# The order of short and full tiles in the last fourteen positions of a fused conv and mixture-of-experts kernel

## The chip, the cores and the metric

The kernel runs on one core of one Trainium2 chip. The metric is the device time of one execution in microseconds (us), the median of several runs. Engines are written as in the profile: PE is TensorE (PEld its weight loads), DVE is VectorE, ACT is ScalarE, POOL is GpSimd, SP is SyncE. SPq and POOLq are the queues on which SP and POOL issue DMAs.

## The reference, cut to what matters

The input is x of 8 x 256 x 16 x 16. A convolution layer with gates, which the change doesn't touch, gives t, 2048 tokens of 256 channels. Then comes a layer of eight experts. Each token goes to its two best experts:

```python
def _L0_ffn_ref(x, Wg, W1, b1, W2, b2):      # 2 x 1024 tokens, D = 256, E = 8, F = 1024
    S = jax.nn.sigmoid(xt @ Wg)
    G, I = jax.lax.top_k(S, 2)
    h = jax.nn.gelu(jnp.einsum('nd,edf->enf', xt, W1) + b1[:, None, :])
    y = jnp.einsum('enf,efd->end', h, W2) + b2[:, None, :]
    combine = jnp.zeros((N, E)).at[jnp.arange(N)[:, None], I].add(G)
    return jnp.einsum('ne,end->nd', combine, y)
...
t = t + _L0_ffn_ref(_ln_t(t), Wg, W1, b1, W2, b2)
```

## The kernel before, in words

The first 110 us or so compute the convolution layer, the gates' logits and the routing. The rest is a loop over tiles of up to 128 rows (token and expert pairs), and the change acts on the order of these tiles.

**Tiles and their bounds.** There are 2048 x 2 = 4096 pairs, so whatever the routing is, 32 + 7 = 39 tiles are enough (TILES, line 53), each of one expert. Expert by expert, those with the most full tiles first, every full tile of 128 rows gets a number; the remainders of the eight experts follow, the largest first. At least FULL = 25 (line 67) tiles are full. The program doesn't know how many more are, but it knows a bound on the rows of each: 128 for tiles 0 to 31, and 112, 96, 80, 64, 48, 32, 16 for tiles 32 to 38. These bounds are ROWS (line 70), and every instruction on a tile is cut to them. In the kernel before, the position of a tile in the loop is its number, so positions 32 to 38 hold the short ones in a row.

**The table.** On DVE each pair gets a tile and a row in it. Line 1326 compares the tile of each pair with a row of forty numbers (`tiles16`, line 1322, from a constant); two matmul groups (`table`, line 834) turn the result into `idx` (the token in each row of each position) and, later, `gates`. `places` (lines 1344 to 1359) works out which expert each position has, and writes it to `texp` in line 1358. DVE then goes on with `rows_T(2)` (line 1384).

**The loop over positions.** PE's `step(n)` (line 870) interleaves two things over eight blocks f: the first layer of tile n (`first`, lines 893 to 906: 48 matmuls in all, with as many moving columns as the tile has rows), and the second layer of tile n-2 (`second`, lines 910 to 917: 16 matmuls of 512 and 256 columns whatever the tile's rows). In block f = 1 it also transposes tile n+1 (`turn`, line 848). Two steps at the end, n = 39 and 40, have a second layer alone. At its start step n waits for `xT_done` of tile n (line 881, the split rows of the tile) and for `h_done` of tile n-2 (line 930, the split hidden values).

Between the steps a tile passes these engines:
- POOL gathers its rows from memory three tiles ahead (`gather`, line 518).
- ACT copies the transposed rows (`turned_hi`, line 642), DVE subtracts to get their low part (`rows_T`, line 1361).
- After the first layer ACT does eight GELU instructions (line 676), and DVE splits the hidden values in two (`halves`, lines 1386 to 1395, instructions of lines 1392 and 1394).
- After the second layer DVE adds the bias and scales by the gate (`scaled`, lines 1397 to 1408, instructions of lines 1404 and 1407).
- POOL adds the rows to the output in memory by an indirect DMA (`add`, line 527). Each add waits for the landing of the one before (line 530), because two tiles may hold the same token. So the adds stand in a chain, in order of position.
- SP loads the two biases of a tile (`biases`, line 402), two positions ahead.

DVE's order in its iteration n is fixed (lines 1410 to 1426): `halves(n-1)`, `rows_T(n+1)`, splits of weights while there are any, `scaled(n-2)`. The weights of the last expert are due by position 22 (FIRST, line 68).

Of the kernel before, what the change touches and what calls it, by code (L numbers as in the profile page):

```python
# [27 lines left out]
ALU = mybir.AluOpType  # L28
# [8 lines left out]
P = 128  # L37
# [3 lines left out]
NBLK = NTOK // P  # L41
# [8 lines left out]
E, F, TOP_K = 8, 1024, 2  # L50
DC, FC = C // P, F // P
SLOTS_MOST = NTOK * TOP_K
TILES = SLOTS_MOST // P + E - 1
TCOL = TILES + 1
# [12 lines left out]
FULL = SLOTS_MOST // P - (E - 1)  # L67
FIRST = [-(-FULL * p // E) for p in range(E)]
MADE_FIRST = -(-SLOTS_MOST // P // E)
ROWS = [P] * (SLOTS_MOST // P) + [P * (E - m) // E for m in range(1, E)]  # L70
QUARTERS = 4
NQ = E * QUARTERS
QF = F * DC // 2
# [16 lines left out]
def _columns(widths):  # L90
    at, out = 0, {}
    for name, n in widths:
        out[name] = slice(at, at + n)
        at += n
    return out, at
# [5 lines left out]
C16, NC16 = _columns([("ident", P), ("earlier", P), ("ones", P), ("bias", P), ("iota", P), ("tiles", TCOL)])  # L101
# [5 lines left out]
def build(nc, x_tok, const, const16, params, w1, w2, b2, out):  # L107
    with ExitStack() as ctx:
        def sb(name, shape, dt=F32):
            return ctx.enter_context(nc.sbuf_tensor(name, shape, dt))  # L110

        def sem(name):
            return ctx.enter_context(nc.semaphore(name))
# [27 lines left out]
        c16 = sb("c16", [P, NC16], F16)  # L141
# [19 lines left out]
        def place(n, at, size):  # L161

            return wt[:, n * EXPERT + at:n * EXPERT + at + size]
# [2 lines left out]
        wgc = turner[:, :, P:P + E]  # L166
        zlg = place(1, 2 * HALVES * (P + E), 2 * NBLK * E).bitcast(F32).rearrange("p (k e) -> p k e", e=E)
        hot = place(3, 0, 2 * NBLK * P).rearrange("p (q r) -> p q r", r=P)
        xn = place(2, 0, EXPERT).bitcast(F32).rearrange("p (k n) -> p k n", n=C)

        eq = view(1152, NBLK * E).rearrange("p (k e) -> p k e", e=E)
# [57 lines left out]
        texpc = sb("texpc", [P, TCOL])  # L229
        texp = sb("texp", [P, TCOL], I32)  # L230
# [10 lines left out]
        def h_ps(s):  # L241
            return ps[:, 1 + 2 * s:3 + 2 * s, :].rearrange("p b n -> p (b n)")
# [61 lines left out]
        logit_done = sem("logit_done")  # L304
        sigl_done = sem("sigl_done")
        sel_done = sem("sel_done")
        prefix_mm = sem("prefix_mm")
        pay_done = sem("pay_done")
        hot_done = sem("hot_done")
        table_mm = sem("table_mm")  # L310
        table_done = sem("table_done")
# [37 lines left out]
        def cut(t, n):  # L349

            return t.rearrange("p (f r) -> p f r", r=P)[:, :, 0:ROWS[n]]

# [97 lines left out]
        def _(pool):  # L450
            nc.gpsimd.memset(xln_pad[:, :, 0:PAD:PAD - 1, :], 0.0)
            nc.gpsimd.memset(xln_pad[:, :, 1:1 + H, 0:PAD:PAD - 1], 0.0).then_inc(pad_zero, 1)
            nc.gpsimd.memset(zrow, 0.0).then_inc(spare_zero, 1)
            nc.gpsimd.memset(minus_half[:, :], -0.5)
            g = nc.gpsimd
            pool.wait_ge(cst_in, 16)
            g.tensor_copy(turner[:, :, 0:P], cc("ident").unsqueeze(1).broadcast_to([P, HALVES, P])).then_inc(turner_set, 1)
# [35 lines left out]
            for u in range(NT // 2):  # L493
# [4 lines left out]
                for s in range(2):  # L498
                    t = 2 * u + s
# [18 lines left out]
            def gather(i):  # L518
                g = i % UNROLL
                if i >= UNROLL:  # L520
                    pool.wait_ge(xT_mm, i - (UNROLL - 1))
                nc.gpsimd.indirect_dma_start(  # L522
                    out=xg[0:ROWS[i], g, :], out_offset=None, in_=xn_rows,
                    in_offset=bass.IndirectOffsetOnAxis(ap=idx[0:ROWS[i], i:i + 1].bitcast(U32), axis=0),
                ).then_inc(g_in[g], 16)

            def add(i):

                if i > 0:
                    pool.wait_ge(add_out, 16 * i)  # L530
                pool.wait_ge(y_done, i + 1)
                nc.gpsimd.indirect_dma_start(  # L532
                    out=out, out_offset=bass.IndirectOffsetOnAxis(ap=idx[0:ROWS[i], i:i + 1].bitcast(U32), axis=0),
                    in_=yb[0:ROWS[i], i % 2, :], in_offset=None, compute_op=ALU.add).then_inc(add_out, 16)

# [10 lines left out]
        def _(act):  # L546
# [116 lines left out]
            for n in range(TILES):  # L663
# [11 lines left out]
                for f in range(FC):  # L675
                    a = nc.scalar.activation(hid[:, s, f * P:f * P + ROWS[n]], h_ps(s)[:, f * P:f * P + ROWS[n]],  # L676
                                             ACT.Gelu_apprx_tanh, bias=b1t[:, n % NBIAS, f:f + 1],
# [281 lines left out]
        def _(dve):  # L959
            v = nc.vector  # L960
            steps = [0]

            def link(ins):

                steps[0] += 1
                ins.then_inc(dve_step, 1)
                dve.wait_ge(dve_step, steps[0])
# [199 lines left out]
            for t in range(NT):  # L1167
                ins = v.bn_aggr(gmv[:, t, :], gbn6[:, t, :])
# [150 lines left out]
            link(v.scalar_tensor_tensor(out=minus_row, in0=near, scalar=MULTIPLES, in1=psum_pick[:, 0],  # L1319
                                        op0=ALU.subtract, op1=ALU.subtract))  # L1320
            dve.wait_ge(c16_in, 16)
            iota16, tiles16 = c16[:, C16["iota"]], c16[:, C16["tiles"]]
            over_tiles = lambda x, n: x.unsqueeze(2).broadcast_to([P, n, TCOL])
            flat = lambda x: x.rearrange("p a k -> p (a k)")
            link(v.tensor_scalar(place16[:, 0], minus_row, -1.0, None, ALU.mult))
# [18 lines left out]
            def places():  # L1344


                tiles = cc("tiles").unsqueeze(2).broadcast_to([P, TCOL, E])
                by_tile = lambda x: x.unsqueeze(1).broadcast_to([P, TCOL, E])
                v.scalar_tensor_tensor(out=end, in0=start, scalar=1.0 / P, in1=full, op0=ALU.mult, op1=ALU.add)
                v.tensor_tensor(out=at_last, in0=behind, in1=full, op=ALU.add)  # L1350
                link(v.tensor_reduce(out=nth, in_=ahead, axis=AX_X, op=ALU.add))
                v.tensor_scalar(nth, nth, -float(E), None, ALU.add)
                v.tensor_tensor(out=texpf[:, :, :], in0=tiles, in1=by_tile(end), op=ALU.is_ge)
                link(v.tensor_tensor(out=texpl, in0=tiles, in1=by_tile(at_last), op=ALU.is_equal))
                link(v.tensor_tensor(out=texpl, in0=texpl, in1=by_tile(nth), op=ALU.mult))
                link(v.tensor_tensor(out=texpf[:, :, :], in0=texpf[:, :, :], in1=texpl, op=ALU.add))
                link(v.tensor_reduce(out=texpc[:, :], in_=texpf[:, :, :], axis=AX_X, op=ALU.add))
                v.tensor_scalar(texp[:, MADE_FIRST:TCOL], texpc[:, MADE_FIRST:TCOL], float(E - 1), None, ALU.min)\
                    .then_inc(table_done, 1)

            def rows_T(n):
                dve.wait_ge(xThi_done, n + 1)
# [10 lines left out]
            for h in range(QUARTERS_FIRST - 1):  # L1373
# [7 lines left out]
            link(v.scalar_tensor_tensor(out=place16[:, 3], in0=psum_pick[:, 1], scalar=GS, in1=place16[:, 2],  # L1381
                                        op0=ALU.mult, op1=ALU.subtract))
            places()
            rows_T(2)

# [119 lines left out]
```

## Time and profile before

| what | value |
|---|---|
| median of 3 runs | 338.26 us (337.83 to 339.22) |
| the profiled execution's own time | 339.53 us |
| its span, from the first to the last instruction | 337.6 us |
| PE busy | 302.4 us, 90% of the span |
| DVE busy | 249.6 us, 74% |
| ACT busy | 179.6 us, 53% |
| POOL busy | 157.1 us, 47% |
| mean granted TensorE clock | 0.952 |

The busy shares are means over stages with different limits. Times within the span are counted from its start. A duration in the profile can overlap the next instruction's start, so the pace of a sequence is read from starts.

### The profile page before, as it was taken

To read this page: it belongs to the slowest core of one execution; us is meant where nothing else is said; L and a number is where in the kernel's file an instruction comes from. 1 tells how busy PE (TensorE), PEld (TensorE's weight loads), DVE (VectorE), ACT (ScalarE), POOL (GpSimd) and SP (SyncE) were. 2 spreads that over 40 slices of the span, in tenths; PEclk is the share of its full clock that TensorE was granted. 3 is DMA by queue.
4 is the path that set the end of the run, shared out by engine and by line. 5 is a ranking of instruction groups with operands and counts; after the bars stand their busy time and mean duration, and the time that the engine had idled before them with its cause. 6 is when DMAs were issued, how large, how long until landed. Compare 5 with 4: busy or idle time off the path is not lost.

```text
span 337.6 us, 8684 instructions
## 1 busy us (share of the span) xinstructions
PE 302.4 (90%) x3050; PEld 228.4 (68%) x3050; DVE 249.6 (74%) x596; ACT 179.6 (53%) x507; POOL 157.1 (47%) x162
## 2 busy tenths in 40 slices
PE   7999999999412898999999999999999999999960
PEld 7787534567311496888888888888888888877730
DVE  4898796779899699878888888888756464665430
ACT  4557484625816175676666767676444535354310
POOL 2315912456410822664745474757545363544331
PEclk9999999999855799999999999999999999999995
DMA  7500000011578384878687778674353433334310
GB/s 220 173 2 1 2 0 1 0 63 67 190 235 241 80 277 150 206 201 213 188 206 194 214 183 232 160 199 73 76 84 65 81 66 69 70 53 60 55 17 2
DMA packets 36361, 39.41 MB, mean 117 GB/s; under 512 B 8448, under 2 KB 32992, under 8 KB 36320
## 3 DMA queue, kind: packets, MB, share of 16 engines
q1 hardware_dynamic: 29344, 29.56, 29.5%
q0 software_dynamic: 6976, 9.31, 16.1%
q8 instruction: 25, 0.41, 0.5%
q14 instruction: 16, 0.13, 0.1%
HBM read 29.74 MB, written 9.11 MB: 115 GB/s over the span
## 4 chain that ended last, share of the span: by engine, by line
PE 73%; DVE 13%; DMA 8%; issue 2%; ACT 0%; POOLq 0%; SPq 0%; POOL 0%
PE ps L914 16%; PE ps L899 8%; PE ps L903 8%; PE ps L901 8%; PE ps L915 8%; DMA out<-fb,idx 7%; PE ps L758 6%; PE ps L739 4%; PE ps L853 2%; PE ps L767 2%; PE ps L771 2%; PE ps L774 2%; PE ps L847 2%; DMA cst<-const 2%; PE ps L711 1%
## 5 line engine op out<-in xcount | busy, mean ns | idle before, releaser
L676 ACT ACTIVATE fb<-ps,b1t 128x128 f32<-128x128 f32 (+7 forms) x312 | 81.7, 373 | 82.7 <-issue 81.0
L914 PE MATMUL ps<-wt,fb 128*128 x312 | 117.0, 379 | 0.0
L899 PE MATMUL ps<-fb,wt 128*128 128x128 f16 (+7 forms) x624 | 114.3, 214 | 2.6 <-DVE fb L1364 2.6
L903 PE MATMUL ps<-fb,wt 128*128 128x128 f16 (+7 forms) x624 | 114.3, 214 | 0.0
L901 PE MATMUL ps<-fb,wt 128*128 128x128 f16 (+7 forms) x624 | 114.2, 214 | 0.0
L532 POOL DMA_INDIRECT out<-fb,idx x39 | 64.3, 1649 | 93.7 <-DVE s2c L1407 54.8
L915 PE MATMUL ps<-wt,fb 128*128 x312 | 85.0, 272 | 0.0
L899 PEld LDWEIGHTS ps<-fb,wt 128*128 x624 | 61.0, 98 | 32.9 <-issue 3.1
L901 PEld LDWEIGHTS ps<-fb,wt 128*128 x624 | 60.4, 98 | 3.3
L522 POOL DMA_INDIRECT fb<-xn_rows,idx x39 | 50.3, 1291 | 25.3 <-DVE idx L1342 12.8
L903 PEld LDWEIGHTS ps<-fb,wt 128*128 x624 | 60.4, 98 | 0.0
L1394 DVE SCALAR_TENSOR_TENSOR fb<-fb 128x1024 f16<-128x1024 f32 (+7 forms) x39 | 44.2, 1133 | 1.3
L1392 DVE TENSOR_SCALAR fb<-fb 128x1024 f16<-128x1024 f32 (+7 forms) x39 | 25.3, 647 | 26.1 <-ACT fb L676 25.4
L972 DVE SCALAR_TENSOR_TENSOR wt<-wt 128x1024 f16<-128x1024 f32 x32 | 38.1, 1216 | 0.0
L550 ACT ACTIVATE wt<-wt 128x1024 f16<-128x1024 f32 x32 | 34.1, 1100 | 5.9 <-DMA wt<-w 5.9
L1404 DVE SCALAR_TENSOR_TENSOR fb<-b2t,ps 128x256 f32<-128x256 f32 (+7 forms) x39 | 16.3, 419 | 25.9 <-PE ps L915 24.7
L914 PEld LDWEIGHTS ps<-wt,fb 128*128 128x128 f16 x312 | 30.5, 98 | 2.7
L915 PEld LDWEIGHTS ps<-wt,fb 128*128 128x128 f16 x312 | 30.5, 98 | 0.3
L758 PE MATMUL ps<-wt,fb 128*96 128x512 f32 x48 | 21.8, 599 | 0.0
L647 ACT ACTIVATE fb<-ps 128x256 f16<-128x256 f32 (+7 forms) x39 | 16.0, 411 | 10.4 <-PE ps L853 10.4
L500 POOL TENSOR_TENSOR fb<-cst,fm 128x256 f32<-128x256 f32 x16 | 10.7, 689 | 21.9 <-PE ps L774 12.9
L1407 DVE CUSTOM_DVE_ANT_0 fb<-ps,fb,gates 128x256 f32<-128x256 f32 (+7 forms) x39 | 18.8, 483 | 1.4
(208 smaller groups left out, 390.4 us busy)
## 6 DMA issues: line engine op xcount, KB each, us to landing
wt<-w SPq DMA_DIRECT2D x32, 512.0 KB, 4.2
b2t<-b SPq DMA_DIRECT2D x39, 128.0 KB, 3.4
out<-xt SPq DMA_DIRECT2D x8, 256.0 KB, 2.1
xn_rows<-wt SPq DMA_DIRECT2D x8, 256.0 KB, 3.3
xt<-x_tok SPq DMA_DIRECT2D x4, 256.0 KB, 4.7
xt<-x_tok SPq DMA_DIRECT2D x2, 512.0 KB, 7.6
b1t<-params SPq DMA_DIRECT2D x39, 4.0 KB, 2.4
fb<-xn_rows,idx POOLq DMA_INDIRECT x39, 3.7
```

What stands on the lines that cost most here:

```text
L522: nc.gpsimd.indirect_dma_start(out=xg[0:ROWS[i], g, :], out_offset=None, in_=xn_rows, in_offset=bass.IndirectOffsetOnAxis(ap=idx[0:ROWS[i] ...
L532: nc.gpsimd.indirect_dma_start(out=out, out_offset=bass.IndirectOffsetOnAxis(ap=idx[0:ROWS[i], i:i + 1].bitcast(U32), axis=0), in_=yb[0:RO ...
L550: nc.scalar.activation(quarter(h, 0), staged(h), ACT.Copy, scale=WS).then_inc(hi_done, 1)
L676: a = nc.scalar.activation(hid[:, s, f * P:f * P + ROWS[n]], h_ps(s)[:, f * P:f * P + ROWS[n]], ACT.Gelu_apprx_tanh, bias=b1t[:, n % NBIAS ...
L758: m = pe.matmul(ps[0:96, TAP_BANK[u], :], tapw[:, k, :], xln_pad[:, 2 * u:2 * u + 2, 1:1 + H, k:k + W], start=(k == 0), stop=(k == TAPS - 1))
L899: pe.matmul(dst, hi, xT[:, s, c * P:c * P + rows], start=(c == 0 and f % 4 == 0), stop=False, skip_group_check=True)
L901: pe.matmul(dst, hi, xT[:, s, (2 + c) * P:(2 + c) * P + rows], start=False, stop=False, skip_group_check=True)
L903: m = pe.matmul(dst, lo, xT[:, s, c * P:c * P + rows], start=False, stop=(c == DC - 1), skip_group_check=True)
L914: pe.matmul(y_ps(s), hhi[:, s, f * P:(f + 1) * P], w, start=(f == 0), stop=False)
L915: m = pe.matmul(y_ps(s)[:, 0:C], hlo[:, s, f * P:(f + 1) * P], hi, start=False, stop=(f == FC - 1))
L972: v.scalar_tensor_tensor(out=quarter(h, 1), in0=staged(h), scalar=WS, in1=quarter(h, 0), op0=ALU.mult, op1=ALU.subtract).then_inc(lo_done, 1)
L1394: v.scalar_tensor_tensor(out=lo, in0=full_h, scalar=HS, in1=hi, op0=ALU.mult, op1=ALU.subtract)\
```

## The change

Positions 0 to 24 hold tiles 0 to 24, as before. From position 25 on, tiles 25 to 31 (bound 128) stand at the odd positions 25, 27 ... 37, and tiles 32 to 38 (bounds 112 down to 16) at the even positions 26, 28 ... 38. The list RUNS describes this as four runs of positions (first, end, step, first tile). The bounds by tile are now BOUND, and ROWS holds them by position.

The row of tile numbers that line 1326 compares with is made on chip: POOL writes it by four iota instructions, one for each run, and DVE waits for them. `places` writes `texp` by four instructions in place of one, each moving the results of one run of tiles to their positions.

```diff
-ROWS = [P] * (SLOTS_MOST // P) + [P * (E - m) // E for m in range(1, E)]
+BOUND = [P] * (SLOTS_MOST // P) + [P * (E - m) // E for m in range(1, E)]
+RUNS = [(0, FULL, 1, 0), (FULL, TILES, 2, FULL), (FULL + 1, TILES, 2, SLOTS_MOST // P), (TILES, TCOL, 1, TILES)]
+TILE_AT = [next(t + (n - lo) // by for lo, hi, by, t in RUNS if lo <= n < hi and (n - lo) % by == 0) for n in range(TCOL)]
+ROWS = [BOUND[t] for t in TILE_AT[:TILES]]
...
+        tiles_at = place(3, 2 * NBLK * P, TCOL)
...
+        wide_set = sem("wide_set")
...
             nc.gpsimd.memset(minus_half[:, :], -0.5)
+            for lo, hi, by, t in RUNS:
+                at = tiles_at[:, lo:hi:by]
+                last_iota = nc.gpsimd.iota(at, [[1, at.shape[1]]], base=t, channel_multiplier=0,
+                                           allow_small_or_imprecise_dtypes=True)
+            last_iota.then_inc(wide_set, 1)
...
             dve.wait_ge(c16_in, 16)
-            iota16, tiles16 = c16[:, C16["iota"]], c16[:, C16["tiles"]]
+            dve.wait_ge(wide_set, 1)
+            iota16, tiles16 = c16[:, C16["iota"]], tiles_at
...
-                v.tensor_scalar(texp[:, MADE_FIRST:TCOL], texpc[:, MADE_FIRST:TCOL], float(E - 1), None, ALU.min)\
-                    .then_inc(table_done, 1)
+                for lo, hi, by, t in RUNS:
+                    first = max(lo, MADE_FIRST)
+                    n = len(range(first, hi, by))
+                    ins = v.tensor_scalar(texp[:, first:hi:by], texpc[:, t + first - lo:t + first - lo + n], float(E - 1),
+                                          None, ALU.min)
+                ins.then_inc(table_done, 1)
```

## Rows read from the trace of the kernel before

**Rows 1.** The page's chain that ended last, shares of the span by engine

```profile
PE 73%; DVE 13%; DMA 8%; issue 2%; ACT 0%; POOLq 0%; SPq 0%; POOL 0%
```

**Rows 2.** Timeline of DVE, line 1404 only: start us, us, instruction [idle before <-releaser]

```profile
284.97 0.42 DVE L1404 SCALAR_TENSOR_TENSOR fb<-b2t,ps 128x256 f32<-128x256 f32 x1 [1.28 <-PE ps L915]
...
290.46 0.42 DVE L1404 SCALAR_TENSOR_TENSOR fb<-b2t,ps 128x256 f32<-128x256 f32 x1 [1.31 <-PE ps L915]
...
295.64 0.42 DVE L1404 SCALAR_TENSOR_TENSOR fb<-b2t,ps 128x256 f32<-128x256 f32 x1 [1.03 <-PE ps L915]
...
300.50 0.42 DVE L1404 SCALAR_TENSOR_TENSOR fb<-b2t,ps 128x256 f32<-128x256 f32 x1 [1.05 <-PE ps L915]
...
305.04 0.42 DVE L1404 SCALAR_TENSOR_TENSOR fb<-b2t,ps 112x256 f32<-112x256 f32 x1 [0.99 <-PE ps L915]
...
309.26 0.42 DVE L1404 SCALAR_TENSOR_TENSOR fb<-b2t,ps 96x256 f32<-96x256 f32 x1 [1.09 <-PE ps L915]
...
313.28 0.42 DVE L1404 SCALAR_TENSOR_TENSOR fb<-b2t,ps 80x256 f32<-80x256 f32 x1 [1.23 <-PE ps L915]
...
317.30 0.41 DVE L1404 SCALAR_TENSOR_TENSOR fb<-b2t,ps 64x256 f32<-64x256 f32 x1 [1.58 <-PE ps L915]
...
321.10 0.41 DVE L1404 SCALAR_TENSOR_TENSOR fb<-b2t,ps 48x256 f32<-48x256 f32 x1 [1.77 <-PE ps L915]
...
323.70 0.41 DVE L1404 SCALAR_TENSOR_TENSOR fb<-b2t,ps 32x256 f32<-32x256 f32 x1 [0.88 <-PE ps L915]
...
326.39 0.41 DVE L1404 SCALAR_TENSOR_TENSOR fb<-b2t,ps 16x256 f32<-16x256 f32 x1 [1.77 <-PE ps L915]
```

**Rows 3.** The chain that ended last, from 296 us on: start us, us, what

```profile
302.26 4.60 DMA out<-fb,idx
...
323.23 3.04 DMA out<-fb,idx
326.27 0.27 issue
```

**Rows 4.** Timeline of POOL, the adds of line 532

```profile
292.22 1.57 POOL L532 DMA_INDIRECT out<-fb,idx  x1 [2.54 <-DVE s2c L1407]
...
326.54 1.32 POOL L532 DMA_INDIRECT out<-fb,idx  x1 [1.95 <-DMA out<-fb,idx]
329.59 1.30 POOL L532 DMA_INDIRECT out<-fb,idx  x1 [1.73 <-DMA out<-fb,idx]
```

**Rows 5.** Line 532 from 292 to 293 us, the add of a full tile

```profile
DMA to landing us min/median/max: 3.8/3.8/3.8
```

**Rows 6.** Line 532 from 329 to 330 us, the last add, 16 rows

```profile
DMA to landing us min/median/max: 2.6/2.6/2.6
```

**Rows 7.** Timeline of all engines, 289.9 to 296 us: tile 31, full, before step 33

```profile
290.19 2.17 ACT L676 ACTIVATE fb<-ps,b1t 128x128 f32<-128x128 f32 x8 [3.08 <-issue]
...
290.26 0.21 PE L899 MATMUL ps<-fb,wt 128*128 128x112 f16 x1
...
292.39 0.69 DVE L1392 TENSOR_SCALAR fb<-fb 128x1024 f16<-128x1024 f32 x1 [0.98 <-ACT fb L676]
...
293.12 1.22 DVE L1394 SCALAR_TENSOR_TENSOR fb<-fb 128x1024 f16<-128x1024 f32 x1
...
294.26 0.35 DVE L1364 TENSOR_TENSOR fb<-ps,fb 128x192 f16<-128x192 f32 x1
```

**Rows 8.** Timeline of DVE, the end of `places` and `rows_T(2)`

```profile
122.01 0.18 DVE L1358 TENSOR_SCALAR texp<-texpc 128x36 int32<-128x36 f32 x1
122.11 0.42 DVE L1364 TENSOR_TENSOR fb<-ps,fb 128x256 f16<-128x256 f32 x1
```

**Rows 9.** Timeline of PE, two starts that waited for `rows_T`

```profile
122.70 0.23 PE L899 MATMUL ps<-fb,wt 128*128 128x128 f16 x1 [0.26 <-DVE fb L1364]
...
130.81 0.22 PE L899 MATMUL ps<-fb,wt 128*128 128x128 f16 x1 [1.29 <-DVE fb L1364]
```

**Rows 10.** Timeline of POOL, the first wait for a DMA

```profile
7.90 0.40 POOL L457 COPY wt<-cst 128x256 f32<-128x256 f32 x1 [5.61 <-DMA cst<-const]
```

## The prediction

> **What bounds the kernel now.** I read the chain that ended last first. PE holds 73% of it and DMA 8% [rows 1]; in order of time, PE carries it from the wait at 130.81 [rows 9] until the second layer of tile 31 is done, and from 302.26 on it is one add after another [rows 3]. So the last 35 us have two limits side by side, and the timelines of DVE and POOL tell how far each gets.
>
> The first is PE's pace. Line 1404 starts 0.20 us after the end of a PE step (290.46 against the first matmul of step 32 at 290.26) [rows 2, 7], so its spacing is the length of the steps: 5.49 for a full tile, taken as 5.50, then 5.18, 4.86, 4.54, 4.22, 4.02, 4.02 and 3.80 for the first layer of 112, 96, 80, 64, 48, 32 and 16 rows, and 2.60 and 2.69 for the last two steps, which have a second layer alone [rows 2].
>
> The second is the chain of adds. An add can start 1.76 us after the start of its tile's line 1404 (292.22 against 290.46) [rows 2, 4], and 0.27 us after the landing of the add before [rows 3]. The last tile was ready at 326.39 + 1.76 = 328.15, but its add started at 329.59 [rows 2, 4]. The backlog at the end is 1.44 us, and that is all that better spacing of the adds alone can give back. After this start come the landing, 2.6 [rows 6], to 332.2, and 5.4 us of program end to 337.6 that I take as constant.
>
> **The change, part by part.** I write Tn for the start of PE's step n. T32 = 290.26 and T25 = 290.26 - 7 x 5.50 = 251.76.
>
> *The order, on PE.* The same columns are moved in another order, so by PE alone T38 stays at 251.76 + 7 x 5.50 + (5.18 + 4.86 + 4.54 + 4.22 + 4.02 + 4.02) = 317.10. But each short step now stands between two full tiles. In short step n DVE must split the hidden values of full tile n-1, and only then the rows of full tile n+1, for which step n+1 waits. Rows 7 show this chain behind a full tile: ACT's GELU from 290.19, DVE's split from 292.39 and 293.12, and `rows_T` at 294.26, that is 4.00 after the step's start. Of a full tile `rows_T` takes 0.42 [rows 8], and PE starts 0.17 after its end (122.11 + 0.42 = 122.53 to 122.70) [rows 8, 9]. So a short step can't be shorter than 4.00 + 0.42 + 0.17 = 4.59. The steps of 112 and 96 rows are longer anyway. Those of 80, 64, 48 and 32 rows are stretched by 0.05 + 0.37 + 0.57 + 0.57 = 1.56, and T38 becomes 318.66. In the old order a short step followed a short tile, whose split was shorter, and this didn't show.
>
> Step 38 (16 rows) has no `rows_T` behind it, but step 39 waits for the hidden values of full tile 37. The split ends 293.12 + 1.22 - 290.26 = 4.08 after the step's start [rows 7]; with 0.17 step 38 lasts 4.25 in place of 3.80. T39 = 322.91. Before it was 321.10 - 0.20 = 320.90 [rows 2], so PE ends 2.0 us later: T40 = 325.51, T41 = 328.20.
>
> *The order, on the add chain.* In the alternation the adds keep up: a full and a short one together take at most 2 x (4.60 + 0.27) = 9.74, and a pair of steps lasts 4.59 + 5.50 = 10.09. So there is no backlog until the end, and the old one is gone. But the last four adds are now full, 32 rows, full, 16 rows, in place of 64, 48, 32, 16. For the full ones I take 3.8 [rows 5], with 3.04 of a 48-row add below [rows 3] and 4.60 of the slowest late full add above [rows 3]; the 32-row add took 329.59 - 0.27 - 326.54 = 2.78 [rows 3, 4].
> - Add 35 is ready at T38 + 0.20 + 1.76 = 320.62 and lands at 324.42.
> - Add 36: its line 1404 stands behind the split of tile 37 on DVE, 318.66 + 4.08 + 1.76 = 324.50. The chain allows 324.69. It lands at 327.47.
> - Add 37 is ready at T40 + 1.96 = 327.47; the chain allows 327.74. It lands at 331.54.
> - Add 38 is ready at 330.16; the chain allows 331.81.
>
> The last add starts at 331.81 in place of 329.59: +2.22. That counts the old backlog as given back; a new one, with full adds in it, has taken its place.
>
> The Trainium skill's DMA: Bandwidth & Descriptors, section Anatomy of one DMA, gives a DMA from GpSimd some 2.0 us plus its bytes at 436 GB/s; as an estimate by that, an add of 128 rows would cost only 0.26 more than one of 16, about 2.9, and the change would add 1.4 us in all. The trace speaks against it with 3.8 beside 2.6 [rows 5, 6], though the 3.8 was measured while bias loads ran.
>
> *`places`.* Three more small instructions on DVE in front of `rows_T(2)`. Line 1358 delays the next by 0.10 (122.01 to 122.11) [rows 8], so I put down 0.09 each, 0.27. They are on the path: PE waits for `rows_T` right behind it (0.26 us) and again at 130.81 (1.29) [rows 9]. Bounds: 0 if the 1.29 were due to something else, and 3 x 0.18 = 0.54 by their durations.
>
> *The iotas and the wait.* Four small instructions on POOL, in front of an idle stretch of 5.61 us [rows 10]; they would have to take more than that to delay the copy behind them. [...]
>
> *What moves along.* The gathers (three tiles ahead on POOL), the bias loads (two ahead on SP) and `turned_hi` on ACT move with their tiles and keep their place among them. Two steps lasted 4.02 + 4.02 = 8.04 before, with no wait for loads, and last at least 10.09 now; POOL's gathers stand behind adds that wait less. I put them at nothing. All weights are in place by position 22.
>
> Sum: 2.22 + 0.27 + 0.03 = 2.5 us. The span goes from 337.6 to 340.1. The profiled execution was 339.53 by its own time, 1.9 above its span, and that is 1.27 above the median; so it becomes 342.0, and the median 338.26 + 2.5 = **340.8 us**.
>
> **The rivals.**
> 1. *A full add with nothing beside it is as quick as a short one* (3.04, as for 48 rows). Then the path is add 37's readiness: 327.47 + 3.04 + 0.27 = 330.78, +1.19, with 0.3 from DVE +1.5: 339.8. For it: at the very end no bias load or gather runs, and adds of 16 to 48 rows differ by only 0.4. Against it: Rows 5 and 6.
> 2. *The other side: the backlog goes and nothing takes its place.* If the 4.59 floor doesn't hold (T38 = 317.10) and step 38's wait hides too, the last add starts at 328.15 + 0.3 in place of 329.59: -1.1, 337.1. It needs add 37 not to matter: with T40 = 320.90 + 2.60 = 323.50, that is ready at 325.46 and has to land within 2.7 us. At 3.6 us this path would already have lost its gain (325.46 + 3.6 + 0.27 + 0.3 = 329.63). Against it: the order on DVE is fixed by the program, and the full adds of the rows took 3.8 and 4.60 [rows 3, 5].
> 3. *Full adds at the end take 4.60 each* [rows 3]. Add 35 lands at 325.22, add 36 starts at 325.49 and lands at 328.27, add 37 starts at 328.54 and lands at 333.14, add 38 starts at 333.41: +3.82, with 0.3 +4.1: 342.4. For it: the add of tile 31 itself took that. Against it: a bias load ran beside that one.
>
> **How the numbers follow.** The forecast, full adds between 3.4 and 4.2, has a chance of 0.63; rival 1 has 0.18, rival 3 0.14, rival 2 0.05. A measurement of this kernel can tell about 0.5%, 1.7 us, from no change. Faster by more than that is next to excluded, since the backlog is 1.44: 0.03. Within 0.5% lie most of rival 1, rival 2, and the low end of the forecast: 0.23. Slower by over 0.5%: 0.74. The range goes from 339.0, somewhat below rival 1 for the spread of the medians and for stretches that come out short, to 342.4, rival 3.
>
> **What would show it.** In the profile after: waits of PE's first matmul for line 1364 at the full positions 31, 33, 35 and 37, each a few tenths of a us; the spacing of line 1404 alternating 5.50 and about 4.59; no waits of adds for the landing of the one before until position 36; then three in a row, with about 3.8 to land for add 37; four instances of line 1358's successor with about 0.1 us each. The prediction is wrong if the last add starts before 329.6, if short steps last 4.0 us, or if full adds land in under 3.4 or over 4.2 us.

## The result, and the profile after

The changed kernel takes 342.11 us (four executions, 341.78 to 342.65) against 338.41 for the kernel before: 1.0101 times as long, with a 95% interval from 1.0083 to 1.0118, that is 2.8 to 4.0 us more. 340.8 was forecast, with a range from 339.0 to 342.4. The direction and the range were right, and the size, 2.5 us, came out about 1.2 too small.

Line numbers shift: 899, 914, 1364, 1392 and 1394, 1404, 1407 and 532 of before are 909, 924, 1379, 1407 and 1409, 1419, 1422 and 542 of after. Where a row of line 1419 in DVE's timeline waited for PE, it gives the start of a step, as in [rows 2]; the rows without a wait are DVE's own pace. Line 1379 is `rows_T`:

```profile
251.26 0.42 DVE L1419 SCALAR_TENSOR_TENSOR fb<-b2t,ps 128x256 f32<-128x256 f32 x1 [1.28 <-PE ps L925]
...
277.79 0.42 DVE L1419 SCALAR_TENSOR_TENSOR fb<-b2t,ps 128x256 f32<-128x256 f32 x1 [2.00 <-PE ps L925]
...
281.59 0.42 DVE L1379 TENSOR_TENSOR fb<-ps,fb 128x256 f16<-128x256 f32 x1
...
287.97 0.42 DVE L1419 SCALAR_TENSOR_TENSOR fb<-b2t,ps 128x256 f32<-128x256 f32 x1 [2.48 <-PE ps L925]
...
291.77 0.42 DVE L1379 TENSOR_TENSOR fb<-ps,fb 128x256 f16<-128x256 f32 x1
...
298.24 0.42 DVE L1419 SCALAR_TENSOR_TENSOR fb<-b2t,ps 128x256 f32<-128x256 f32 x1 [3.23 <-PE ps L925]
...
300.17 0.70 DVE L1407 TENSOR_SCALAR fb<-fb 128x1024 f16<-128x1024 f32 x1 [0.98 <-ACT fb L686]
...
302.04 0.42 DVE L1379 TENSOR_TENSOR fb<-ps,fb 128x256 f16<-128x256 f32 x1
302.37 0.40 DVE L1419 SCALAR_TENSOR_TENSOR fb<-b2t,ps 64x256 f32<-64x256 f32 x1
...
308.50 0.42 DVE L1419 SCALAR_TENSOR_TENSOR fb<-b2t,ps 128x256 f32<-128x256 f32 x1 [3.48 <-PE ps L925]
...
312.30 0.42 DVE L1379 TENSOR_TENSOR fb<-ps,fb 128x256 f16<-128x256 f32 x1
...
318.68 0.42 DVE L1419 SCALAR_TENSOR_TENSOR fb<-b2t,ps 128x256 f32<-128x256 f32 x1 [3.54 <-PE ps L925]
322.48 0.41 DVE L1419 SCALAR_TENSOR_TENSOR fb<-b2t,ps 32x256 f32<-32x256 f32 x1
```

The first row is 0.20 after the start of step 25 (T25 = 251.06), that of 318.68 is 0.20 after T38. A pair of a full and a short step lasts 10.18, 10.27, 10.26 and 10.18 us (277.79 to 287.97, to 298.24, to 308.50, to 318.68), where PE's own work on the last of them is 5.50 + 4.02 = 9.52. From T25 to T38 it is 67.42 us, against 65.34 by the lengths of before. What a reader should see beside the spacing: the row at 302.37 has no idle time in front of it. In a short step DVE still waits 0.98 us for ACT's GELUs of the full tile (until 300.17), but from there it goes without a pause through the split and the rows of the next tile to this instruction. And `rows_T` starts 4.00 after the step's start in all four stretched steps, as forecast (T32 = 287.77 to 291.77, T34 = 298.04 to 302.04, and so on).

PE's waits after 135 us. The kernel before has none there; its last is the one at 130.81 [rows 9]. The columns are the engine and line, what it waited for, and the us in total, times, longest:

```profile
PE ps L909 <- DVE fb L1379: 1.5, 3, 0.6
PE ps L924 <- DVE fb L1409: 0.3, 1, 0.3
```

And PE's timeline at those four places, with the start of step 31 ahead of them:

```profile
282.27 0.22 PE L909 MATMUL ps<-fb,wt 128*128 128x128 f16 x1
...
292.54 0.22 PE L909 MATMUL ps<-fb,wt 128*128 128x128 f16 x1 [0.39 <-DVE fb L1379]
...
302.81 0.22 PE L909 MATMUL ps<-fb,wt 128*128 128x128 f16 x1 [0.58 <-DVE fb L1379]
...
312.99 0.22 PE L909 MATMUL ps<-fb,wt 128*128 128x128 f16 x1 [0.50 <-DVE fb L1379]
...
322.70 0.39 PE L924 MATMUL ps<-wt,fb 128*128 x1 [0.26 <-DVE fb L1409]
```

The three waits for `rows_T` are the starts of the full steps 33, 35 and 37; the last row is step 39, which waits for the split of tile 37. Step 31 was forecast to wait too. The profile counts no wait there, but PE starts 0.26 after the end of `rows_T` (281.59 + 0.42 = 282.01 to 282.27), 0.14 later than the 4.54 us of PE's own work on step 30 would have it.

The end, in the chain that ended last (start us, us, what), to be held against [rows 3], and the landing of the add that starts at 328.18, from the view of line 542:

```profile
318.68 0.43 DVE fb L1419
...
320.40 3.79 DMA out<-fb,idx
324.19 0.27 issue
324.45 3.46 DMA out<-fb,idx
327.91 0.27 issue
328.18 0.91 POOL out L542
```

```profile
DMA to landing us min/median/max: 3.7/3.7/3.7
```

These are the adds of positions 35 (full), 36 (32 rows) and 37 (full). The last add started at 332.11. Counted from line 1404 or 1419 of step 25, it started 332.11 - 251.26 = 80.85 us later in the changed kernel, and 329.59 - 251.97 = 77.62 later in the kernel before (251.97 is 290.46 less seven steps of 5.50, rounded). I call this distance the tail below. It grew by 3.2.

The span alone, 340.1 in place of 337.6, looks like the forecast 2.5 to the tenth, but that is luck: in this execution DVE's first `rows_T` of the loop came at 114.97 us, in the one of before at 115.87. The stretch in front of the loop differs by this much between executions, also of kernels with the front unchanged (114.3 to 115.9), so I compare tails and medians.

DVE's end of `places`, with four writes in one row, against [rows 8]:

```profile
120.59 0.49 DVE L1368 TENSOR_REDUCE texpc<-wt 128x40 f32<-128x320 f32 x1
121.11 0.38 DVE L1372 TENSOR_SCALAR texp<-texpc 128x21 int32<-128x21 f32 x4
121.41 0.41 DVE L1379 TENSOR_TENSOR fb<-ps,fb 128x256 f16<-128x256 f32 x1
```

From the reduce to `rows_T` it is 0.82 us, against 0.62 (121.49 to 122.11) in the kernel before: 0.20 for three more instructions.

### The profile page after: what moved, and what is told of

Read it like the earlier page. It is cut to its first block and busy times, and to the rows that moved or that the text cites. A ratio compares the mean times of both kernels' runs of the same rounds, so it can differ in the third digit from the quotient of the medians.

```text
span 340.1 us, 8691 instructions
## 1 busy us (share of the span) xinstructions
PE 302.5 (89%) x3050; PEld 228.0 (67%) x3050; DVE 250.3 (74%) x599; ACT 179.9 (53%) x507; POOL 158.2 (47%) x166
## 5 line engine op out<-in xcount | busy, mean ns | idle before, releaser
L909 PE MATMUL ps<-fb,wt 128*128 128x128 f16 (+7 forms) x624 | 114.3, 214 | 4.2 <-DVE fb L1379 4.2
L913 PE MATMUL ps<-fb,wt 128*128 128x128 f16 (+7 forms) x624 | 114.3, 214 | 0.0
L532 POOL DMA_INDIRECT fb<-xn_rows,idx x39 | 51.1, 1311 | 24.4 <-DVE idx L1353 12.8
```

Of the source, the lines that this page charges most:

```text
L532: nc.gpsimd.indirect_dma_start(out=xg[0:ROWS[i], g, :], out_offset=None, in_=xn_rows, in_offset=bass.IndirectOffsetOnAxis(ap=idx[0:ROWS[i] ...
L909: pe.matmul(dst, hi, xT[:, s, c * P:c * P + rows], start=(c == 0 and f % 4 == 0), stop=False, skip_group_check=True)
L913: m = pe.matmul(dst, lo, xT[:, s, c * P:c * P + rows], start=False, stop=(c == DC - 1), skip_group_check=True)
```

## The experiments

Theory A is that of the prediction: a floor under the short steps, set by DVE, and full adds in the chain at the end. Against it stand B (the adds are the whole loss), C (PE's lateness is the whole loss) and D (a part lies in the front). All medians stand beside those of the kernel before on the same chip.

### The old order with the new instructions

```diff
-RUNS = [(0, FULL, 1, 0), (FULL, TILES, 2, FULL), (FULL + 1, TILES, 2, SLOTS_MOST // P), (TILES, TCOL, 1, TILES)]
+RUNS = [(0, FULL, 1, 0), (FULL, FULL + 7, 1, FULL), (FULL + 7, TILES, 1, FULL + 7), (TILES, TCOL, 1, TILES)]
```

> The changed kernel with its iotas, DVE's wait and four writes of texp, but with the tiles in their old order (position = tile). Theory A (the extra instructions cost what three more small DVE instructions cost, the rest of the loss is the order): 0.2 to 0.3 us above the kernel before, 338.6 to 338.8; POOL's copy behind the iotas within 0.3 us of before. Theory D (a part of the loss comes from the front, not from the order): 339.0 or more.

Measured: 339.25 against 339.06 before; ratio 1.0012 (0.9993 to 1.0031), so -0.2 to 1.1 us. The tail is 77.85 us. The end of `places` is the same 0.82 us. The loss is in the order; D has no room for more than about 1 us and none in the trace. The iotas are hidden, as POOL's timeline of this kernel shows:

```profile
2.33 0.46 POOL L462 IOTA wt<- 128x25 f16 x4
7.29 0.40 POOL L467 COPY wt<-cst 128x256 f32<-128x256 f32 x1 [4.51 <-DMA cst<-const]
```

All four take 0.46 us together, and POOL still waits 4.51 us for the constants.

### Less of the split, and shorter adds

```diff
+                if n >= FULL and ROWS[n] == P:
+                    full_h, hi, lo = full_h[:, :, 0:16], hi[:, :, 0:16], lo[:, :, 0:16]
                 v.scalar_tensor_tensor(out=lo, in0=full_h, scalar=HS, in1=hi, op0=ALU.mult, op1=ALU.subtract)\
```

> The changed kernel; for the full tiles at positions 25 to 37 the low part of the hidden values (line 1409) is made for 16 of 128 rows only and left stale for the others, some 0.9 us less on DVE per full tile. Theory A (a floor of about 4.75 us under the short steps, set by DVE, and then the chain of adds): the floor falls below the short steps' own 4.0 to 4.2 us, no waits of PE for line 1379 are left, step 38 lasts 3.8, T38 comes 2.3 us sooner, and the time falls by 2.3 to 339.8. Theory B (the adds at the end are the whole loss): no change, 342.1. Theory C (PE's lateness is the whole loss, the adds follow): 339.4.

Measured: 339.92 against 339.06; ratio 1.0043 (1.0021 to 1.0066), 0.7 to 2.2 us above the kernel before, in place of 2.8 to 4.0. The tail is 78.72, 2.1 less than in the changed kernel. After 135 us PE has no wait for another engine left. Three rows of line 1421 (the old 1419) show the short steps at PE's own pace:

```profile
306.19 0.42 DVE L1421 SCALAR_TENSOR_TENSOR fb<-b2t,ps 128x256 f32<-128x256 f32 x1 [3.02 <-PE ps L925]
...
310.21 0.41 DVE L1421 SCALAR_TENSOR_TENSOR fb<-b2t,ps 48x256 f32<-48x256 f32 x1 [0.74 <-PE ps L925]
...
315.71 0.42 DVE L1421 SCALAR_TENSOR_TENSOR fb<-b2t,ps 128x256 f32<-128x256 f32 x1 [3.37 <-PE ps L925]
```

The step of 32 rows lasts 4.02 and the full one 5.50, and DVE now idles 0.74 us where it had no idle time. B falls: the adds of positions 35 to 37 are about as long as before (3.8, 3.3 and 3.8 to land), and yet more than half of the loss is gone.

The other half:

```diff
+                rows = 16 if i in (TILES - 4, TILES - 2) else ROWS[i]
                 nc.gpsimd.indirect_dma_start(
-                    out=out, out_offset=bass.IndirectOffsetOnAxis(ap=idx[0:ROWS[i], i:i + 1].bitcast(U32), axis=0),
-                    in_=yb[0:ROWS[i], i % 2, :], in_offset=None, compute_op=ALU.add).then_inc(add_out, 16)
+                    out=out, out_offset=bass.IndirectOffsetOnAxis(ap=idx[0:rows, i:i + 1].bitcast(U32), axis=0),
+                    in_=yb[0:rows, i % 2, :], in_offset=None, compute_op=ALU.add).then_inc(add_out, 16)
```

> The changed kernel; the adds of positions 35 and 37 write their first 16 rows only, the other rows of these two tiles are left out of the output. Theory A: these two adds land in 2.6 in place of 3.8 and 3.7, the last add then starts about 0.4 us behind its own tile, at 1.5 us less: 340.6. The stretched steps stay. Theory B (adds alone): about 3.2 less, 338.9. Theory C (PE alone): 342.1. Beside it: if the 32-row add of position 36 lands in 2.8 in place of 3.46 here, it was the full add in front of it that made it slow.

Measured: 340.63 against 339.06; ratio 1.0058 (1.0034 to 1.0083), 1.2 to 2.8 us above the kernel before. The tail is 79.16, 1.7 less than in the changed kernel; PE's four waits are still there. C falls: with PE just as late, a part of the loss is gone. POOL's timeline:

```profile
320.22 1.30 POOL L543 DMA_INDIRECT out<-fb,idx  x1 [4.61 <-DVE s2c L1423]
323.98 1.33 POOL L543 DMA_INDIRECT out<-fb,idx  x1 [2.46 <-DVE s2c L1423]
327.16 1.30 POOL L543 DMA_INDIRECT out<-fb,idx  x1 [1.85 <-DMA out<-fb,idx]
330.17 1.28 POOL L543 DMA_INDIRECT out<-fb,idx  x1 [1.71 <-DMA out<-fb,idx]
```

The second of these adds waits for its own tile (DVE) where it waited for a landing in the changed kernel; the third starts 3.18 after the second, so the 32-row add took 2.91 here.

> The less split low parts of the full tiles from position 25 on and the short adds of positions 35 and 37, both at once. Theory A: 3.7 us less than the changed kernel, 338.4, about that of the kernel before. Theory B: as with the short adds alone, theory C: as with the less split alone.

The edit is the two above together. Measured: 338.65 against 339.06; ratio 0.9992 (0.9976 to 1.0009). The tail is 77.56, that of the kernel before (77.62). With the DVE floor and the full adds both out of the way, the alternating order costs no more than 0.3 us by the interval. So the two together are the loss, as far as these runs can tell.

As a control, the first of the two edits on the kernel before:

> The kernel before; for tiles 25 to 31 the low part of the hidden values is made for 16 of 128 rows only, as in the less split version of the changed kernel, and left stale for the others. Theory A: DVE's split is hidden behind PE in the old order, no change, 338.4 within 0.3. Rival (the split is on the path in any order, or the lighter work speeds up something else): 337.4 or less, and the gain of the less split version of the changed kernel is then no evidence for the floor.

Measured: 338.89 against 339.02; ratio 0.9995 (0.9976 to 1.0013), tail 78.17. In the old order DVE's split is hidden behind PE, and less of it gives nothing. The gain above belongs to the alternation. The same control for the short adds was not run; in the old order the last four adds have 64 rows and fewer, and no full one stands among them.

### Alternating only three short tiles

```diff
-RUNS = [(0, FULL, 1, 0), (FULL, TILES, 2, FULL), (FULL + 1, TILES, 2, SLOTS_MOST // P), (TILES, TCOL, 1, TILES)]
+RUNS = [(0, FULL, 1, 0), (FULL, FULL + 6, 2, FULL), (FULL + 1, FULL + 6, 2, SLOTS_MOST // P),
+        (FULL + 6, FULL + 10, 1, FULL + 3), (FULL + 10, TCOL, 1, FULL + 10)]
```

> The tiles of 112, 96 and 80 rows alternate with full ones from position 25 on (their steps are about as long as the floor), then come the other four full tiles, then 64, 48, 32 and 16 rows in a row. Theory A: nearly no stretch, the adds of the last four positions as in the kernel before; the last add starts 0.5 to 0.6 us later than in the kernel before counted from the start of step 25, and 0.3 come from DVE: 339.3. Rival (each alternated pair costs its share, whatever its size): about half of 3.7, 340.2.

Measured: 340.24 against 339.02; ratio 1.0046 (1.0021 to 1.0071), 0.7 to 2.4 us above the kernel before. The interval holds the 0.9 of theory A as well as the 1.9 of its rival, and the timing doesn't decide. The profiled execution speaks for A: no wait of PE after 135 us, and a tail of 77.54, where A had put it 0.5 to 0.6 above that of the kernel before (77.62). But it was the shortest of this kernel's executions (338.68), and where the others lose is not shown. The order is no gain in any case.

### PE's start after a wait

The prediction took 0.17 us from the end of `rows_T` to PE's first matmul [rows 8, 9]. In the changed kernel it is 0.35 at steps 33 and 35 (302.04 + 0.42 to 302.81, above) and 0.26 and 0.27 at steps 31 and 37. The trace of before had a longer lag too, at the second start of [rows 9]: its `rows_T`, in DVE's timeline, ends at 130.53, 0.28 ahead of 130.81.

```profile
130.11 0.42 DVE L1364 TENSOR_TENSOR fb<-ps,fb 128x256 f16<-128x256 f32 x1
```

At the start of a step PE's queue has five address computations between the two waits and the first matmul. This version does them ahead of the waits:

```diff
-                if one:
-                    pe.wait_ge(xT_done, n + 1)
-                if n == 2:
-                    pe.wait_ge(gelu_done, 1)
...
                 apart = n == 2
+                addresses(0, one, two and not apart)
+                if one:
+                    pe.wait_ge(xT_done, n + 1)
+                if n == 2:
+                    pe.wait_ge(gelu_done, 1)
                 if two and not apart:
                     wait_second()
                 for f in range(FC):
-                    addresses(f, one, two and not apart)
+                    if f > 0:
+                        addresses(f, one, two and not apart)
```

> The changed kernel; at the start of each step PE works out the five weight addresses of the first block before it waits for xT_done and h_done, not behind the waits. Theory E (the 0.35 us from the end of line 1379 to PE's first matmul, in place of 0.17, are this address work behind the wait): the three waits of PE in the profile shrink by about 0.18 each, the first matmul starts 0.17 to 0.2 after the end of line 1379, and the last add starts 0.5 us sooner, counted from line 1419 of step 25 (80.3 in place of 80.85). Rival (the lag is that of the semaphore and the engine): 0.35 as before, 80.85.

> The changed kernel with the address work ahead of the waits, as in the look before, now timed. From that look: T38 comes 0.9 us sooner than in the changed kernel, so 342.1 - 0.9 = 341.2 by the step lengths alone, 340.7 if its shorter waits in front of the loop count too, 2.2 to 2.8 above the kernel before. If it is at 342.1 or more, the lag wasn't on the path.

> The changed kernel once more, unaltered, beside the next one on the same chip: how large its loss is in more executions, and how its 32-row add (3.46 us in the first trace) and its lags (0.35) come out again. Theory A: 2.8 to 4.0 us above the kernel before; lags of 0.3 to 0.4 us again.

> The changed kernel with the address work ahead of the waits, once more, beside the changed kernel on the same chip. By its steps 0.9 us less than the changed kernel; 2 us or more less would mean that the shorter waits do more than the step lengths show.

Measured: a first trace gave a tail of 79.38. Timed, 340.30 against 338.85, ratio 1.0035 (1.0019 to 1.0052), tail 79.33: 0.6 to 1.8 us above the kernel before, where 2.2 to 2.8 had been expected. Then beside the unaltered changed kernel on one chip: the changed kernel 342.00 against 338.77, ratio 1.0107 (1.0074 to 1.0139), tail 80.86; addresses first 339.77, ratio 1.0042 (1.0021 to 1.0063), tail 79.33. The two waits that remain at full steps, in this last run of the version with addresses first, from the timelines of DVE and PE:

```profile
301.34 0.42 DVE L1380 TENSOR_TENSOR fb<-ps,fb 128x256 f16<-128x256 f32 x1
...
311.33 0.42 DVE L1380 TENSOR_TENSOR fb<-ps,fb 128x256 f16<-128x256 f32 x1
```

```profile
301.82 0.23 PE L904 MATMUL ps<-fb,wt 128*128 128x128 f16 x1 [0.29 <-DVE fb L1380]
...
311.80 0.23 PE L904 MATMUL ps<-fb,wt 128*128 128x128 f16 x1 [0.29 <-DVE fb L1380]
```

`rows_T` ends at 301.76 and PE starts 0.06 later, and 0.05 later at the second; in the changed kernel's second trace it ended at 302.29 + 0.42 = 302.71 and PE started at 303.06, 0.35 later (0.27 at step 37). So 0.2 to 0.3 of each restart was address work behind the wait, more than the 0.18 of theory E. In the tail the version saves 1.5 us: 0.9 by the steps up to T38 (66.53 in place of 67.45), and the rest mostly by the 32-row add, which landed in 2.8 in place of 3.3 (below). By the medians it saves 2.2, with intervals that allow the 1.5, so it isn't shown that the shorter waits do more than the step lengths.

The same edit on the kernel before:

> The kernel before, with PE's address work for the first block of a step ahead of the step's waits. The kernel before waits for line 1364 three times only, at the start of its tile loop, so a lag that is 0.1 to 0.3 shorter there gives 0.3 to 0.6 us: 338.6 where the kernel before is at 339.0, at the edge of what can be told from no change. If it is clear of the kernel before, it beats both kernels.

Measured: 338.88 against 338.85; ratio 0.9999 (0.9978 to 1.0021). No gain that can be told from none; PE's three waits in the front sum to 2.3 us, against 2.6 in the kernel before. So no version that does the whole work came out ahead of the kernel before.

### One short add

The edit is that of the short adds, with `i == TILES - 4` (position 35) alone.

> The changed kernel; the add of position 35 alone writes its first 16 rows only (the others are left out of the output), that of position 37 is whole. Theory A: add 36 starts as soon as its tile is ready, at most 0.1 sooner than before, and add 37 stays; the last add starts 0.1 to 0.6 us sooner than in the changed kernel, 80.3 to 80.8 counted from line 1419 of step 25, against 79.2 with both adds short: nearly all of that gain is add 37's. Theory F (the 32-row add took 3.46 since a full add went before it): it lands in 2.8 to 2.9 here. If it takes 3.3 or more, F falls.

Measured, in one execution: the tail is 80.14, 0.7 less than in the changed kernel, a little more than expected. The 32-row add landed in 2.7, the full add of position 37 in 3.8. Of the 1.7 us that both short adds gave, some 1.0 (80.14 - 79.16 = 0.98, one execution of each) are thus add 37's, not nearly all. As to theory F: here the 32-row add is quick behind a short add, but with both edits it took 3.5 behind a short one (325.22 - 0.27 - 321.41 = 3.54), and with addresses first 2.8 behind a full one (326.30 - 0.27 - 323.27 = 2.76). F falls.

## Why the prediction was right, and where its size was off

- *The order on PE.* The floor was the right step, and a cut of DVE's work removed it. 66.90 us were forecast from T25 to T38, 67.42 measured. The 4.00 and the 0.42 held; the mis-sized term is PE's start. `rows_T` of step 34 ends at 302.04 + 0.42 = 302.46 and PE starts at 302.81, 0.35 later, so the floor of steps 32 and 34 is 4.77, and that of steps 30 and 36, with lags of 0.26 and 0.27, is 4.68 and 4.69, not 4.59. The 0.17 had been read at a step with a first layer alone [rows 9]. The other start of [rows 9], 130.81, is of a step with both layers, and the lag there was 0.28. The kernel before with its address work ahead of the waits starts at these two places 0.06 and 0.05 after `rows_T` (121.22 to 121.28 and 129.22 to 129.27). So both lags were mostly address work; a step with both layers has five of these computations behind its waits, one with a first layer alone has four. Why the lag is 0.27 at some steps and 0.35 at others stays open.
- *Step 38.* Forecast 4.25, measured 322.70 - 318.48 = 4.22.
- *The adds.* The full ones were taken at 3.8 and landed in 3.79 and 3.66; rivals 1 (3.04) and 3 (4.60) are out, although the time came out beside rival 3's 342.4. The 32-row add was taken at 2.78, from the kernel before, and landed in 3.46: 0.68 too little (0.52 in the second trace). This is the larger of the two mis-sized terms in the first trace, and why this add was slow stays open.
- *The sum of the tail.* 2.22 forecast, 3.22 measured: +0.52 by the steps, +0.68 by the 32-row add, -0.14 by add 37, and -0.04 by the start of add 35; the rest is rounding.
- *`places`.* 0.27 forecast, 0.20 measured.
- *The iotas and the wait.* The iotas were put at nothing, and that was right. DVE's wait stands in the sum with 0.03, which no run shows: the two instructions around it start 0.22 apart in both kernels (100.62 and 100.84 before, 100.88 and 101.10 after), so the wait cost nothing that the traces show.
- *What moves along.* Put at nothing, and no wait for a gather or a bias load appears in PE's waits.
- *From the tail to the median.* 3.22 + 0.20 is 3.4, inside the interval of 2.8 to 4.0. The medians themselves are 3.7 apart, and in the second timing 3.2.
- *Rival 2*, the gain from spacing the adds, is out: the adds did keep up until position 35, but the loss behind that was larger than the backlog. One detail was wrong: at positions 28, 30, 32 and 34 the adds did wait for the landing of the full one before, which had been excluded until position 36. It was less than half a us each time (the add of position 30 was ready at 292.19 + 1.76 = 293.95 and started at 294.39), and the next full step made up for it.
- *Two slips in the rivals*, of no weight for the forecast: in rival 1 add 37 is held by the add before it until 324.50 + 2.78 + 0.27 = 327.55, 0.08 later than its readiness, and in rival 2 it would have to land within 2.4 and not 2.7 us, since the 0.27 comes on top.
- The trace of before was at the short end. The tails of four executions in the old order, two of them of the kernels with extra or moved instructions, one with the lighter split, are 77.62, 77.85, 78.17 and 78.48, and those of the changed kernel 80.85 and 80.86. One tail can be off by some 0.4 us either way, by the landings of the adds. Against the mean of the four, 78.0, the growth is 2.8 and not 3.2.

The fit in the Trainium skill's DMA: Bandwidth & Descriptors, section Anatomy of one DMA, by which an add of 128 rows would, as an estimate, cost 0.26 more than one of 16, doesn't hold here: the full adds at the very end, with no gather or bias load running, took 3.66 and more, the 16-row add 2.6. The measurement decides.

## What to carry to other kernels

Before short pieces are put between long ones, look at what else is done in the time of a short one: here the chain of ScalarE's and the vector engine's work for its long neighbours (4.00 + 0.42 = 4.4 us from the step's start) was longer than the short step itself (4.0 to 4.2), and what was hidden in a row of equals became the bound. In a chain of dependent transfers the last few count in full, so the smallest belong at the end. And a wait that never waits hides the work behind it in its queue: when it begins to wait, that work is on the path.

## What the runs showed of the hardware that was not expected

- PE's five address computations behind a wait cost 0.2 to 0.3 us of each restart (0.27 to 0.35 from the end of `rows_T` to PE's start with them behind the wait, 0.05 to 0.06 with them ahead of it).
- The landing of one and the same 32-row add falls into two groups: 2.7 to 2.9 us in the old order (2.78 in the first trace), with three alternated tiles (2.7) and with addresses first (2.7 to 2.8, three traces), and 3.3 to 3.5 in the changed kernel (two traces), with less split and with both edits; with short adds and the whole split it was 2.7 and 2.9. The size of the add before it doesn't explain this, and neither does the order alone. The cause stays open.
- POOL's four iotas of up to 25 columns took 0.46 us together.
